# First layer's routed experts: packed weight transfers into six slots, two row buffers, unrolled loop

### What is the reference?

```python
# per batch of 512 tokens; x here is the 0/1 mask of the first layer's scores
topk_w, topk_idx = top_k(softmax(x @ gate_w.T), 6)
g = silu(einsum('ech,ehf->ecf', buf, w_gate))     # buf: up to 128 rows of each of 64 experts
u = einsum('ech,ehf->ecf', buf, w_up)
d = einsum('ecf,efh->ech', g * u, w_down)
y = sum over a token's 6 experts of d * topk_w
y = y + silu(x @ sh_gate.T) * (x @ sh_up.T) @ sh_down.T
...
x = x + y                                        # first layer
x = x + ffn7(causal_conv(x, cond) + b)           # second layer: shared expert and 7 routed ones
```

### Which lines change?

- The host lays an expert's three matrices out as one array `w_exp[e]` of 128 x 4,352 words, 17,408 bytes for each partition. The third chunk of the down matrix has 96 rows, and 32 rows of zeros fill it up.
- SyncE loads an expert in one transfer into one of six slots instead of two buffers. A slot is free when the down product that read it is done. The first expert's weights are loaded in the first stage.
- Adds alternate between `acc0[0]` and `acc0[1]`; an add waits for the one before it in its own buffer. `acc0[1]` is zeroed in the first stage (17 transfers of 256 KB). In the convolution's stage GpSimd adds `acc0[1]` into `acc0[0]`, four tiles first and then a batch at a time, and the loads of `x1` wait for it.
- Gathers go four experts ahead (four row buffers, four output buffers), with indices read from the table in place, without a copy.
- The gate, up and down products have two PSUM banks each, `sil` and `hT` two buffers.
- The loop over the 64 experts is unrolled on every engine. The order of the work on TensorE, VectorE and ScalarE stays that of before.

```diff
+SLOT0 = 2 * 4 * F0 + 3 * D
+SLOTS0 = 6
...
-        acc0 = dram("acc0", (T + P, D))
+        acc0 = [dram(f"acc0_{i}", (T + P, D)) for i in range(2)]
...
+        first_w = sb("first_w", [P, SLOT0], till=held)
...
-                for rows in (acc0, y_rows, out):
+                for rows in (acc0[0], y_rows, out):
                     sp.dma_start(rows[T:T + P, :], zeros).then_inc(init_out, 16)
-                sp.wait_ge(init_out, 96)
+                for t in range(TT + 1):
+                    sp.dma_start(acc0[1][t * P:(t + 1) * P, :], zeros).then_inc(init_out, 16)
+                sp.dma_start(first_w[:, :], w_exp[0]).then_inc(w0_in[0], 16)
+                sp.wait_ge(init_out, 16 * (6 + TT + 1))
...
+        ringw = sb("ringw", [P, (SLOTS0 - 1) * SLOT0], till=middle)
...
+        def routed0():
+            slot_w = [first_w[:, :]] + [ringw[:, i * SLOT0:(i + 1) * SLOT0] for i in range(SLOTS0 - 1)]
...
+            def weights(n, m):
+                return slot_w[n % SLOTS0][:, m * IN:(m + 1) * IN]
+            with nc.Block() as block:
+                @block.sync
+                def _(sp):
+                    sp.dma_start(table, slots0.rearrange("(p c) w -> p (c w)", p=P)).then_inc(table_in, 16)
+                    for n in range(1, E0):
+                        if n >= SLOTS0:
+                            sp.wait_ge(d_ready, n - SLOTS0 + 1)
+                        sp.dma_start(slot_w[n % SLOTS0], w_exp[n]).then_inc(w0_in[n % SLOTS0], 16)
+                @block.gpsimd
+                def _(pool):
+                    def gather(n):
+                        if n >= 4:
+                            pool.wait_ge(x_turned, n - 3)
+                        pool.indirect_dma_start(xrow[n % 4], None, mask_rows,
+                                                bass.IndirectOffsetOnAxis(table[:, 2 * n:2 * n + 1].bitcast(U32), 0)
+                                                ).then_inc(rows_in[n % 4], 16)
+                    def add(n):
+                        pool.wait_ge(o_ready, n + 1)
+                        if n >= 2:
+                            pool.wait_ge(add_done[n % 2], 16 * (n // 2))
+                        pool.indirect_dma_start(acc0[n % 2], bass.IndirectOffsetOnAxis(table[:, 2 * n:2 * n + 1].bitcast(U32), 0),
+                                                ob[n % 4], None, compute_op=ALU.add).then_inc(add_done[n % 2], 16)
+                    pool.wait_ge(table_in, 16)
+                    for n in range(4):
+                        gather(n)
+                    for n in range(E0):
+                        if n + 4 < E0:
+                            gather(n + 4)
+                        if n:
+                            add(n - 1)
+                    add(E0 - 1)
...
+                @block.scalar
+                def _(act):
+                    def round_off(n, m, rounded, done):
+                        if m == 0:
+                            act.wait_ge(w0_in[n % SLOTS0], 16 * (n // SLOTS0 + 1))
+                        if n >= 2:
+                            act.wait_ge(done, n - 1)
+                        act.copy(parts[n % 2][m][0], weights(n, m)).then_inc(rounded, 1)
...
+                    for n in range(E0):
+                        if n + 1 < E0:
+                            round_off(n + 1, 0, g_rounded, g_ready)
+                        silu(n)
+                        if n + 1 < E0:
+                            round_off(n + 1, 1, u_rounded, u_ready)
+                        if n:
+                            scale(n - 1)
+                    scale(E0 - 1)
...
+                @block.vector
...
+                    for n in range(E0):
+                        if n:
+                            copy_h(n - 1)
+                        if n + 1 < E0:
+                            leave(n + 1, 0, g_rounded, g_left)
+                        product(n)
+                        if n + 1 < E0:
+                            copy_x(n + 1)
+                            leave(n + 1, 1, u_rounded, u_left)
...
+                @block.tensor
...
+                    def down(n):
+                        pe.wait_ge(h_copied, 2 * n + 2)
+                        if n >= 2:
+                            pe.wait_ge(o_ready, n - 1)
+                        for c, (f, k) in enumerate(F0C):
+                            mm = pe.matmul(d_ps[n % 2][:, :], hT[n % 2][0:k, c, :],
+                                           slot_w[n % SLOTS0][0:k, 2 * IN + c * D:2 * IN + (c + 1) * D],
+                                           start=c == 0, stop=c == len(F0C) - 1)
+                        mm.then_inc(d_ready, 1)
+                    turn_x(0)
+                    for n in range(E0):
+                        gate(n)
+                        if n:
+                            turn_h(n - 1)
+                        up(n)
+                        if n + 1 < E0:
+                            turn_x(n + 1)
+                        if n:
+                            down(n - 1)
+                    turn_h(E0 - 1)
+                    down(E0 - 1)
...
-        expert_stage("e0", E0, F0, F0C, BF16, mask_rows, slots0, E0, acc0, 2 * 4352, M2,
-                     ((w_gate, w_up, w_down), wbuf))
...
                         if more:
+                            if t == 0:
+                                sp.wait_ge(merged, 16 * (b + 1))
                             sp.dma_start(x1[t], acc0_t[n + TB]).then_inc(x1_in[t], 16)
                 for t in range(TB):
+                    sp.wait_ge(merged_first[t], 16)
                     sp.dma_start(x1[t], acc0_t[t]).then_inc(x1_in[t], 16)
...
             @block.gpsimd
             def _(pool):
+                for t in range(TB):
+                    pool.dma_start(acc0[0][t * P:(t + 1) * P, :], acc0[1][t * P:(t + 1) * P, :],
+                                   accum_op=ALU.add, max_dma_last_dim=4 * D).then_inc(merged_first[t], 16)
+                for b in range(1, B):
+                    if b > 1:
+                        pool.wait_ge(merged, 16 * (b - 1))
+                    pool.dma_start(acc0[0][b * S:(b + 1) * S, :], acc0[1][b * S:(b + 1) * S, :],
+                                   accum_op=ALU.add, max_dma_last_dim=4 * D).then_inc(merged, 16)
```

More of the change, by code:

```diff
@@ L84, in end, with build @@
         self.i, self.n = None, self.start + count * self.per
-def build(nc, x, fside, cond, gate0, w_gate, w_up, w_down, sh_in, sh_down, conv_b, w_res,
+def build(nc, x, fside, cond, gate0, w_exp, sh_in, sh_down, conv_b, w_res,
           gate1, gate1_b, biases, c_f32, c_i32, out):
@@ L110, in build @@
         ci = sb("ci", [P, 49], I32)
+        held = ctx.enter_context(ExitStack())
+        first_w = sb("first_w", [P, SLOT0], till=held)
         early = ctx.enter_context(ExitStack())
@@ L176, in build @@
         dve_did = sem("dve_did")
+        w0_in = [sem(f"w0_in{i}") for i in range(SLOTS0)]
         with nc.Block() as block:
@@ L453, in build @@
         ITEMS = TB * HALVES
-        acc0_t = acc0[0:T].rearrange("(t p) d -> t p d", p=P)
+        acc0_t = acc0[0][0:T].rearrange("(t p) d -> t p d", p=P)
         x_tp = x.rearrange("(t p) d -> t p d", p=P)
@@ L826, in build, with buf, silu, scale @@
         middle = ctx.enter_context(ExitStack())
-        PART0 = DC * F0
-        space0 = sb("space0", [P, 14000], till=middle)
-        parts0 = sb("parts0", [P, 8 * PART0], F32R, till=middle)
+        ringw = sb("ringw", [P, (SLOTS0 - 1) * SLOT0], till=middle)
+        parts0 = sb("parts0", [P, 8 * DC * F0], F32R, till=middle)
         rows0 = sb("rows0", [P, 2 * D], F32R, till=middle)
+        space0 = sb("space0", [P, 4 * (D // 2) + 2 * 384 + 3 * 352 + 4 * D], till=middle)
+        def routed0():
+            slot_w = [first_w[:, :]] + [ringw[:, i * SLOT0:(i + 1) * SLOT0] for i in range(SLOTS0 - 1)]
+            at = [0]
+            def buf(words, dt=F32):
+                at[0] += words
+                return take(space0, at[0] - words, words, dt)
+            xrow = [buf(D // 2, BF16) for _ in range(4)]
+            hT = [buf(384).rearrange("p (c n) -> p c n", c=3) for _ in range(2)]
+            sil, gu = [buf(F0) for _ in range(2)], buf(F0)
+            ob = [buf(D) for _ in range(4)]
+            IN = DC * F0
+            parts = [[[parts0[:, (4 * u + 2 * m + k) * IN:(4 * u + 2 * m + k + 1) * IN] for k in range(2)]
+                      for m in range(2)] for u in range(2)]
+            xT = [rows0[:, u * D:(u + 1) * D].rearrange("p (c n) -> p c n", c=DC) for u in range(2)]
+            table = take(misc, M2, 2 * E0)
+            gate_ps, up_ps, d_ps = PS[0:2], PS[2:4], PS[4:6]
+            h_ps, x_ps = PS[6][:, :], PS[7][:, 0:D // 2].bitcast(BF16)
+            names = ("x_turned x_copied g_ready sil_ready u_ready gu_ready h_turned h_copied d_ready o_ready "
+                     "g_rounded g_left u_rounded u_left table_in")
+            (x_turned, x_copied, g_ready, sil_ready, u_ready, gu_ready, h_turned, h_copied, d_ready, o_ready,
```

(119 more changed lines are left out.)

### Where does the old version spend its time?

One profiled execution on the slowest core, in us unless ns is written; L12 is line 12 of the kernel. 1 busy time (PEld: TensorE's weight loads), 2 busy tenths in 40 slices (PEclk: granted clock), 3 DMA queues, 4 the chain that ended last, 5 costly groups with the idle time before them and its releaser, 6 DMA issues. The chain is left out here.

```text
span 1893.8 us, 26113 instructions
## 1 busy us (share of the span) xinstructions
PE 1517.8 (80%) x7097; PEld 1184.5 (63%) x7097; DVE 1128.7 (60%) x1848; ACT 842.0 (44%) x1134; POOL 715.7 (38%) x656
## 2 busy tenths in 40 slices
PE   0567839889788677777777659993999999999997
PEld 0456727666455455555555458772788888888886
DVE  7999876563165455555555457673555656555563
ACT  5678922222144334433434333331455655556553
POOL 3200005433544433444343303323355555555553
PEclk9999999889898888988988879997999999999999
DMA  6000001111399889998998732213843433333332
GB/s 236 0 0 0 0 22 46 45 34 45 109 314 302 275 252 292 316 282 271 293 297 272 212 123 68 67 62 115 320 96 61 122 55 57 59 61 51 60 55 45
DMA packets 96468, 255.27 MB, mean 135 GB/s; under 512 B 16112, under 2 KB 18928, under 8 KB 93104
## 3 DMA queue, kind: packets, MB, share of 16 engines
q1 hardware_dynamic: 66096, 198.05, 29.6%
q0 software_dynamic: 30336, 56.78, 15.8%
HBM read 206.36 MB, written 48.43 MB: 135 GB/s over the span
## 5 line engine op out<-in xcount | busy, mean ns | idle before, releaser
L1252 PE MATMUL ps<-split,cols 128*128 128x512 f32 x2160 | 525.1, 397 | 5.8 <-DVE cols L1184 4.1
L1252 PEld LDWEIGHTS ps<-split,cols 128*128 128x128 f32 x2160 | 399.2, 189 | 84.9 <-DVE cols L1184 4.7
L1179 DVE TENSOR_TENSOR split<-ring,split 128x2048 fp32r<-128x2048 f32 x90 | 206.0, 2289 | 135.4 <-ACT split L1090 134.0
L494 POOL DMA_INDIRECT slots<-misc x96 | 106.6, 1110 | 334.5 <-DVE misc L658 306.5
L1288 PE MATMUL ps<-space 128*128 128x512 f32 (+1 forms) x384 | 228.7, 743 | 0.7 <-DVE space L1158 0.7
L1252 PE MATMUL ps<-parts,rows 128*128 128x352 f32 x1024 | 220.3, 358 | 4.4 <-DVE parts L1179 2.4
L1179 DVE TENSOR_TENSOR parts<-space,parts 128x1408 fp32r<-128x1408 f32 x128 | 207.2, 1620 | 25.0 <-ACT parts L1082 24.9
L1082 ACT CAST parts<-space 128x1408 fp32r<-128x1408 f32 x128 | 174.6, 1364 | 57.6 <-DMA space<-in_w_gate 40.5
L1252 PEld LDWEIGHTS ps<-parts,rows 128*128 128x128 f32 x1024 | 170.7, 193 | 40.3 <-issue 39.2
L1090 ACT CAST split<-ring 128x2048 fp32r x90 | 172.2, 1913 | 31.5 <-DMA ring<-in_w_res 30.3
L1074 ACT ACTIVATE space<-ps,misc 128x512 f32<-128x512 f32 x64 | 44.2, 690 | 289.6 <-PE ps L1288 289.6
(11 more groups left out here) (221 smaller groups left out, 2154.3 us busy)
## 6 DMA issues: line engine op xcount, KB each, us to landing
space<-in_w_gate SPq DMA_DIRECT2D x64, 704.0 KB, 6.8
space<-in_w_up SPq DMA_DIRECT2D x64, 704.0 KB, 8.4
space<-in_w_down SPq DMA_DIRECT2D x64, 512.0 KB, 5.4
ring<-in_w_res SPq DMA_DIRECT2D x21, 1024.0 KB, 7.2
space<-in_w_down SPq DMA_DIRECT2D x64, 192.0 KB, 6.3
out_rows<-misc SPq DMA_DIRECT2D x17, 256.0 KB, 2.0
front<-in_x SPq DMA_DIRECT2D x4, 1024.0 KB, 10.9
front<-in_x SPq DMA_DIRECT2D x16, 256.0 KB, 2.8
```

The costliest lines, as they stand in the source:

```text
L1179: dve.tensor_tensor(parts[t.u][m][1], loads[1][m][t.u] if loads else matrix(found, m), parts[t.u][m][0], ALU.subtract).then_inc(left[m], 1)
L1252: mm = pe.matmul(bank[:, 0:width], cols_t[r][:, c, :], parts[t.u][m][w][:, c * width:(c + 1) * width], start=c + k == 0, stop=c == DC - 1 ...
```

### How long did it take before?

| | |
|---|---|
| time, median of 3 runs | 1905.11 us (1896.82 to 1911.47) |
| profiled execution, span | 1893.8 us |
| TensorE, VectorE, ScalarE, GpSimd busy, of the span | 80%, 60%, 44%, 38% |
| DMA over the span | 255.27 MB, 135 GB/s |
| routed experts of the first layer | from 507.7 us (first load) to about 1094 us |

### Did it help?

Change in run time: -6.1%.

The changed kernel takes 1781.6 us (1777.7 to 1782.3) against 1901.0 us of the kernel before beside it, a ratio of 0.939 with a 95% interval of 0.935 to 0.944: 119 us less. The forecast, 1,832 us between 1,798 and 1,868, had the direction and less than two thirds of the size.

What follows compares the result with a forecast made beforehand. Order of adds and gathers held the kernel back; once gone, DMA transfers bind at 7.75 us an expert. 75 us less for 64 experts, 5 less at the start, 7 more for the merge: 73 less, 1,832 us, between 1,798 and 1,868.

Steps and rivals of the forecast that it cites:

- That the waits would go and transfers remain: First layer's experts: the change removes the order of chained adds and late gathers; the DMA transfer stays, 8.06 of 8.9 us.
- The interval of 7.75 us: First layer, time per expert after the change: 7.51 us of DMA work at 97% busy, against 8.93; 75 us less over 64.
- 5.61 us for weights: First layer, engine time for an expert's 2.23 MB at the second layer's 24.8 GB/s on each engine, against 6.16 us before.
- 1.90 us for gathers and adds: First layer, queue q0's engine time for each expert, taken unchanged from the kernel before (21.3% of the time).
- 97% busy: First layer, assumed busy share of the DMA engines after the change; turns 7.51 us of work into 7.75 us.
- The start, 5 us less: Start of the experts' stage: the first expert's weights lie ready, saving about 5 us.
- The merge, 7 us more: Before the second layer's first rows load: the second buffer must be merged, an add landing 6.2 us after issue; about 7 us more.
- The strongest way to the other side: Experts' stage: long rows stream no faster, padding, fetches, adds fill waiting; interval stays 8.9 us, 1,913 us; no own chance.

### Why was the prediction right in direction and too small?

**The main cause.** In the kernel before, an add into the DRAM rows waited for the landing of the add before it, and gathers stood behind it in GpSimd's program. GpSimd waited 172 us of a 500 us stretch, and the 16 DMA engines moved 285 GB/s. With two row buffers two adds are under way, the engines always have packets, and long rows of weights then let them move 380 GB/s. With the chain put back alone the changed kernel took 1892.6 us, nothing measurable under the one before (ratio 0.998, interval 0.994 to 1.001). The two row buffers alone, in the kernel before, gave 65 us net (1900.1 to 1835.5). On top of them slots, early gathers and the unrolled program gave 9 us (to 1827.0), within the spread of those runs, and long rows in one transfer 45 us (to 1781.6). What each is worth depends on the other: with the chain kept, long rows cost 28 us (1864.6 with short, 1892.6 with long), and the second row buffer was worth 111 us beside long rows and 38 us beside short ones (1864.6 to 1827.0).

**That the waits would go and transfers remain: right.** The prediction said that the order of adds and gathers kept the engines from filling up and that they bind once it is gone. The interval of an expert fell from 8.93 to 6.93 us. With the down matrices not loaded it fell on to 5.77 us, TensorE busy 300 of 300 us, and the kernel took 1713.4 us: transfers bound the changed kernel, and TensorE is below, at the 5.80 us read before. The landings of the adds are not a second bound: with four slots instead of six GpSimd no longer stood for them, and the time was the same, 1784.7 us.

**The interval of 7.75 us: the step that failed.** It was the sum of 5.61 us for weights and 1.90 us for gathers and adds, divided by "97% busy"; 6.93 us were measured, worth 52 us over 64 experts, against 119 - 73 = 46 us that the forecast missed in all. (The start and the merge, below, took back 14 us, and 8 us are the earlier begin of the experts' stage, which differs as much between runs of kernels with the same first stages.) Of the 0.82 us, half is the work: 5.36 us for weights and 1.77 for gathers and adds, 0.38 us less, 0.40 when divided by 0.97. The other half, 0.42 us, is the divisor: the shares of the two queues add up to 103% and not 97%. Above 100%, the packets of the two queues must overlap in time, so a share is the time of open packets and not a use of capacity; with the down matrices not loaded it was 103% too, at 318 GB/s instead of 380. In bytes the sum asked for 338 GB/s (2.23 and 0.39 MB in 7.75 us), while in the kernel before the second layer's loads had kept 410 to 437 GB/s for 5.4 us, in the last 18 of these 40 slices of 1340 to 1352 us:

```profile
GB/s 437 369 478 423 382 478 355 492 437 410 382 27 0 0 0 0 0 137 164 137 218 300 410 410 410 437 437 437 437 437 410 410 437 437 437 410 410 437 437 437
```

The same step was short with two row buffers alone in the kernel before: 8.1 us expected, 7.61 measured.

**Why 5.61 was too high.** I used the rate of rows of 8 KB for rows of 17 KB. A packet of q1 took 147 ns at 3.2 KB on average before (0.690 x 16 x 500 us over 37,541 packets) and 592 ns at 15.5 KB after. A line through the two is 30 ns and 27.5 GB/s, and gives 291 ns for the second layer's loads with 7.2 KB, which took 290. By this line an expert had 1.26 us of fixed cost over 16 engines in 670 packets before, and now has 0.27 us in 145. The line is an estimate and does not hold everywhere: with the down matrices not loaded a packet of 10.0 KB took 457 ns where it gives 395, and with the chain put back one of 15.5 KB took 633 ns. What is measured is that at equally full engines short rows in four transfers moved 332 GB/s and long rows in one 380. The Trainium skill, "DMA: Bandwidth & Descriptors", section "Where 436 GB/s comes from", puts the 16 ports at 435 GB/s together, by estimate 27.2 each; the slope of 27.5 GB/s is near it. The same section lets the memory side bind at about 358 GB/s for transfers between HBM and SBUF. The 380 GB/s of this trace include adds, and loads and gathers alone were 342 GB/s, below it; but the loads of 410 to 437 GB/s above, on one core, exceed it, and the measurement decides.

**The start, 5 us less: wrong.** The first expert's weights lay ready, but its rows did not. Its gather landed 7.1 us after issue, behind five loads, against 4.1 before, and TensorE's first gate product came 12.2 us into the stage instead of 10.0, 2 us more.

**The merge, 7 us more: half of it.** It cost 13 to 17 us in every kernel that had it (the part behind the experts took 812 to 816 us against 799), 14 us in the changed one. The forecast had the wait of the first rows for their tile, which is 6.4 us. It left out that SyncE issues the next stage's matrices in turn with these rows, so that the second matrix left 5.9 us later, and that the merges share the engines with them: their loads landed in 14.3 us instead of 10.4.

**The strongest way to the other side: it did not happen.** Long rows do stream faster, and the padding of 64 KB an expert is within the 5.36 us measured; the fetches of the unrolled program took 0.2% of the engines' time between 560 and 910 us.

### What carries over to other kernels?

A chain of dependent transfers can leave the DMA engines idle at a 90% busy share: look at what the issuing engine waits for, and give the chain a second destination if its writes only have to be apart, with the merge counted in the stage where it lands, beside that stage's own loads. Break the chain first and lengthen rows then; in the other order the long rows cost 28 us here. Size what is left from both sides. The packet times of the queues added up, not divided by an assumed share, gave 7.51 us an expert: too long, since packets of two queues overlap. The bytes at the best rate seen (2.62 MB at 430 GB/s) give 6.1 us: too short, since in the changed kernel gathers and adds moved 13.9 GB/s on each engine in their busy time, the weights 26.1. The measured 6.93 us lay between.

### What was not expected of the hardware?

- With the engines kept full, an add's time to landing went from 6.2 to 12.9 us while the kernel became faster. There the latency was a result of the load. With one chain of adds it was the cost: 7.9 us to land and 0.8 us to the next issue made the 8.75 us of an expert.
- With one chain of adds, the slowest landing of an add was 12.2 us beside 2.2 MB loads against 9.6 us beside four smaller loads, at equal medians (7.4 and 7.3 us), some 30 adds in each.
- TensorE's granted clock in the stage rose from 0.88 to 0.99 of full speed (from stretches at both 1.2 and 2.4 GHz to nearly all at 2.4), with no stand for a gather above 2.8 us where there were some of 6.7 us. What the clock was worth by itself no run separated; TensorE was busy 302 of 350 us in the changed kernel and 379 of 500 us before.
